# Cross-attention and FFN block: one gate bank of 64 rows, decay matrix by column tiles, constants made on chip, fillers and a new order

**Profiler page.** One profiled execution on the slowest core, in us unless ns is written; L12 is line 12 of the kernel. 1 busy time (PEld: TensorE's weight loads), 2 busy tenths in 40 slices (PEclk: granted clock), 3 DMA queues, 4 the chain that ended last, 5 costly groups with the idle time before them and its releaser, 6 DMA issues.

```text
span 70.9 us, 1868 instructions; the slowest of 8 cores (67.6 to 70.9 us)
## 1 busy us (share of the span) xinstructions
PE 55.4 (78%) x640; PEld 39.3 (55%) x640; DVE 52.4 (74%) x177; ACT 45.7 (64%) x123; POOL 38.4 (54%) x66
## 2 busy tenths in 40 slices
PE   4997069999995799999961207999989939799960
PEld 1332037999893578987940104574445516787950
DVE  2970669900499379788999996279999999999730
ACT  5111095860889479873389999857789846897610
POOL 6300089992007100859996996007790998999000
PEclk9999965558999999999999855579999999999999
DMA  0977998000000000000000000000000000002222
GB/s 0 218 163 174 308 293 333 26 9 0 0 9 0 0 5 5 9 0 0 9 0 0 5 0 0 0 0 0 0 0 0 0 0 0 5 9 74 74 76 72
DMA packets 1881, 3.33 MB, mean 47 GB/s; under 512 B 208, under 2 KB 1104, under 8 KB 1872
## 3 DMA queue, kind: packets, MB, share of 16 engines
q1 hardware_dynamic: 1872, 3.21, 15.8%
HBM read 2.69 MB, written 0.52 MB: 45 GB/s over the span
## 4 chain that ended last, share of the span: by engine, by line
PE 37%; POOL 20%; issue 12%; DVE 10%; DMA 8%; ACT 6%; POOLq 1%; SPq 1%; DVEq 0%; ACTq 0%
DMA x_all<-x 8%; PE ps L1080 6%; PE ps_logits L1094 6%; PE ps L980 6%; POOL x L394 4%; PE ps_logits L963 4%; PE ps L1123 3%; POOL wall L387 3%; PE ps L993 3%; POOL x L399 3%; POOL wy L381 2%; POOL hq L429 2%; POOL xg L407 2%; PE ps_logits L1123 2%; POOL xq L413 2%
## 5 line engine op out<-in xcount | busy, mean ns | idle before, releaser
L421 POOL TENSOR_TENSOR hg<-hs,hw 128x352 bf16<-128x352 f32 x7 | 6.4, 933 | 2.5 <-DVE hs L882 2.0
L1080 PE MATMUL ps<-wT,xqT 128*128 128x352 f32 x16 | 6.9, 531 | 0.5 <-ACT xqT L579 0.5
L1094 PE MATMUL ps_logits<-wT,xqT 128*128 128x352 f32 x14 | 6.0, 522 | 1.3 <-DVE hs L882 1.2
L780 DVE SCALAR_TENSOR_TENSOR C<-ps_logits,D 128x512 f32<-128x512 f32 x8 | 5.3, 690 | 1.9 <-ACT D L519 1.6
L344 POOL TENSOR_SCALAR kTm<-ctx_T,pk 128x1024 f32<-128x1024 f32 x1 | 2.9, 2852 | 6.7 <-DMA ctx_T<-ctxT 6.7
L954 PE MATMUL ps_logits<-warm 128*128 128x512 bf16 x14 | 5.7, 591 | 1.1 <-DVE warm L662 1.1
L381 POOL TENSOR_TENSOR wy<-wall,ww 128x384 f32<-128x384 f32 x3 | 3.2, 1081 | 6.0 <-DVE wall L906 6.0
L519 ACT ACTIVATE D<-ps 128x512 f32<-128x512 f32 x8 | 4.8, 596 | 2.4 <-PE ps L1029 2.2
L429 POOL TENSOR_TENSOR hq<-hg,hsz 128x352 f32<-128x352 bf16 x7 | 5.4, 785 | 0.1
L407 POOL TENSOR_TENSOR xg<-xs,xw 128x256 bf16<-128x256 f32 x4 | 2.9, 728 | 4.5 <-ACT xw L575 4.5
L853 DVE SCALAR_TENSOR_TENSOR ps_logits<-ps_logits,rstd,silu 128x352 f32<-128x352 f32 (+1 forms) x7 | 3.9, 566 | 1.8 <-ACT silu L586 1.7
(11 more groups left out here) (139 smaller groups left out, 166.9 us busy)
## 6 DMA issues: line engine op xcount, KB each, us to landing
cb<-c SPq DMA_DIRECT2D x1, 832.0 KB, 9.2
wall<-wts SPq DMA_DIRECT2D x1, 576.0 KB, 7.6
x_all<-x SPq DMA_DIRECT2D x2, 256.0 KB, 4.3
ctx_T<-ctxT SPq DMA_DIRECT2D x2, 256.0 KB, 6.2
out<-out_sb SPq DMA_DIRECT2D x3, 128.0 KB, 1.8
cw<-centre SPq DMA_DIRECT2D x1, 128.0 KB, 6.2
out<-out_sb SPq DMA_DIRECT2D x2, 64.0 KB, 1.6
pk<-pack SPq DMA_DIRECT2D x1, 64.0 KB, 2.5
```

Of the source, the lines that this page charges most:

```text
L421: g.tensor_tensor(hg[t % RING][:, cut], hs[t % RING][:, cut], hw[t % RING][:, cut], ALU.subtract).then_inc(s_hg, 1)
L780: v.scalar_tensor_tensor(out=C[t % RING][:].rearrange("p a b s -> p a (b s)"), in0=lgs[:, :, (t % 4) * 2 * S:(t % 4 + 1) * 2 * S], scalar= ...
L1080: te.matmul(GG[t][:, 0:I], xqT[:, t, :], wT[:, 0, 0:I], start=True, stop=True).then_inc(s_gate, 1)
L1094: te.matmul(GU[t][:, 0:I], xqT[:, t, :], wT[:, 1, 0:I], start=True, stop=True).then_inc(s_up, 1)
```

**Timings so far.**

| | before |
|---|---|
| time, median of 3 runs | 72.64 us (72.51 to 74.13) |
| the profiled execution: time | 72.66 us |
| the profiled execution: span of its slowest core | 70.9 us |
| PE busy (matmul) | 55.4 us, 78% |
| DVE busy | 52.4 us, 74% |
| ACT busy | 45.7 us, 64% |
| POOL busy | 38.4 us, 54% |
| mean granted TensorE clock, slowest core | 0.904 |
| DMA moved | 3.33 MB, of it the bf16 constants 832 KB by the page |

**Task.**

```python
def mlstm(q, k, v, ig, fg):                      # per batch element and head: S=64, DH=16, 8 heads
    cs = cumsum(log_sigmoid(fg))
    log_D = where(tril, cs[s] - cs[t] + ig[t], -inf)
    m = max(log_D, axis=t)
    C = (q @ (k / sqrt(DH)).T) * exp(log_D - m)
    return (C / (maximum(abs(sum(C)), exp(-m)) + EPS)) @ v
def attention(q, c):                             # k = v = c; the gates are linear in [q, c, c]
    ig, fg = concat(q, c, c) @ igate + ib, concat(q, c, c) @ fgate + fb
    return head_layernorm(mlstm(q, c, c, ig, fg)) * outnorm
def fp4_linear(x, w):                            # both quantised to FP4 in blocks of 16
    return fp4_quant_dequant(x) @ fp4_quant_dequant(w).T
x = x + attention(layernorm(x), ctx)
z = layernorm(x)
x = x + fp4_linear(silu(fp4_linear(z, w_gate)) * fp4_linear(z, w_up), w_down)
```

**Change tried.**

- The two gates share one bank: rows 0 to 63 are f, rows 64 to 127 are i, each row once. The gate steps are two, not four. Everything made from the gates has 64 partitions.
- The decay sum is one scan per batch element of a pair that adds `fm` and subtracts `lg`.
- log D of a tile is built by 2 matmuls of 512 columns (mask), 4 of 256, 8 of 128 and 4 of 256, each with an output of 64 partitions. The selection (`pick`) and mask (`hide`) are made by GpSimd; the 832 KB of bf16 constants are no longer loaded. ScalarE no longer places the parts by head (`place_a`, `place_a2`) and VectorE no longer spreads the maximum (`max_row`); ScalarE makes two casts.
- `mask_k` is cut in halves: the first by ScalarE and VectorE, the second by GpSimd. VectorE copies half of qT.
- x is loaded as the first two transfers; the centring matrix travels in the pack, the output norm row with the weights.
- 11 opening matmuls keep the clock warm, not 14. After the second and the third `turn_weights`, 8 filler matmuls of 512 columns each are put (`keep_busy`).
- The lists of steps of all engines have a new order.

```diff
-        GF, GI = ps[5][:, 0:P], ps[6][:, 0:P]
+        GATE = ps[5][:, 0:P]
+        GF, GI = GATE[0:S], GATE[S:P]
...
-        VC = [ps[3], ps[4]]
+        VC = [ps[6], ps[4]]
...
-        BUSY = ps[2]
+        BUSY = ps[0]
...
             sp.dma_start(x_all[:, 0:4, :], x[:, 0:4, :]).then_inc(s_x[0], 16)
+            sp.dma_start(x_all[:, 4:8, :], x[:, 4:8, :]).then_inc(s_x[1], 16)
             sp.dma_start(pk[:], pack).then_inc(s_pack, 16)
-            sp.dma_start(x_all[:, 4:8, :], x[:, 4:8, :]).then_inc(s_x[1], 16)
             sp.dma_start(ctx_T[:, 0:TOK // 2], ctxT[:, 0:TOK // 2]).then_inc(s_ctx[0], 16)
             sp.dma_start(ctx_T[:, TOK // 2:TOK], ctxT[:, TOK // 2:TOK]).then_inc(s_ctx[1], 16)
-            sp.dma_start(cw[:], centre).then_inc(s_centre, 16)
-            sp.dma_start(wall[:], wts).then_inc(s_w, 16)
-            sp.dma_start(cb[:].bitcast(U16), c16).then_inc(s_c16, 16)
+            sp.dma_start(wall_wn[:], wts).then_inc(s_w, 16)
...
+            def row_picks(_):
+                pool.wait_ge(s_ident, 2)
+                g.tensor_tensor(pick[:], ident[:, 0:S], ident[:, S:P], ALU.add).then_inc(s_pick, 1)
+            def hidden_steps(_):
+                g.memset(hide[:], 0.0).then_inc(s_hide, 1)
+                pool.wait_ge(s_hide, 1)
+                g.affine_select(hide[:], hide[:], [[1, S]], ALU.is_ge, MASKED, 0, -1).then_inc(s_hide, 1)
...
-            def place_a(h2):
-            def place_a2(h2):
+            def a_part1(_):
+                act.wait_ge(s_pd, 1)
+                a.activation(p01[S:P], pd[:], ACT.Copy).then_inc(s_p1, 1)
+            def max_part1(_):
+                act.wait_ge(s_nd, 1)
+                a.activation(n01[S:P], nd[:], ACT.Copy).then_inc(s_n1, 1)
...
-            def log_sigmoid(_):
-            def decay(_):
+            def decay(b2):
+                half = slice(b2 * S, (b2 + 1) * S)
                 dve.wait_ge(s_fm, 1)
                 dve.wait_ge(s_lg, 1)
-                v.tensor_tensor(lf[:], fm[:], lg[:], ALU.subtract).then_inc(s_lf, 1)
-                v.tensor_tensor_scan(cs[:], keep[:].rearrange("p b s -> p (b s)"), lf[:], 0.0, ALU.mult, ALU.add
-                                     ).then_inc(s_cs, 1)
+                v.tensor_tensor_scan(cs[:, half], fm[:, half], lg[:, half], 0.0, ALU.add, ALU.subtract).then_inc(s_cs, 1)
...
-            def max_part1(_):
-            def max_row(_):
...
             def log_d(t):
                 wait(pe, s_exp, t - 1)
-                pair = asel[:, t * A4:(t + 1) * A4].unsqueeze(2).broadcast_to([P, A4, S])
+                for h2 in range(H2):
+                    te.matmul(LD[t][S * h2:S * h2 + S, :].rearrange("p (g s) -> p g s", s=S), pick[0:S],
+                              hide[:].unsqueeze(1).broadcast_to([S, 2 * A4, S]), start=True, stop=False)
+                out_of = LD[t][:].rearrange("p (a b s) -> p a b s", a=A4, b=2)
+                picks = pick[:, t * NH:(t + 1) * NH].rearrange("p (a h) -> p a h", h=H2)
                 for b2 in range(2):
-                    te.matmul(dst, a01[:, b2 * P:(b2 + 1) * P], pair, start=True, stop=False)
-                    te.matmul(dst, a2m[:, b2 * P:(b2 + 1) * P], rowm[:, t * A4 * S:(t + 1) * A4 * S],
-                              start=False, stop=False)
-                    mm = te.matmul(dst, sel1[:, t * P:(t + 1) * P], row1[:, :, b2, :], start=False, stop=True)
+                    for h2 in range(H2):
+                        te.matmul(out_of[S * h2:S * h2 + S, :, b2, :], p01[:, b2 * S:(b2 + 1) * S],
+                                  picks[:, :, h2].unsqueeze(2).broadcast_to([P, A4, S]), start=False, stop=False)
+                for a4 in range(A4):
+                    for h2 in range(H2):
+                        te.matmul(LD[t][S * h2:S * h2 + S, a4 * P:(a4 + 1) * P],
+                                  picks[:, a4, h2:h2 + 1].broadcast_to([P, S]), n01[:], start=False, stop=False)
+                for b2 in range(2):
+                    for h2 in range(H2):
+                        mm = te.matmul(out_of[S * h2:S * h2 + S, :, b2, :], p2[:, b2 * S:(b2 + 1) * S],
+                                       picks[0:S, :, h2].unsqueeze(2).broadcast_to([S, A4, S]), start=False, stop=b2 == 1)
                 mm.then_inc(s_logd, 1)
...
             def keep_busy(count):
-                pe.wait_ge(s_wev, 2)
+                pe.wait_ge(s_c, T)
                 for _ in range(count):
                     te.matmul(BUSY[:], warm[:], warm[:].unsqueeze(1).broadcast_to([P, 4, P]), start=True, stop=True)
...
-                    (keep_warm, 14), (turn_q, 0), (turn_q, 1), (centre_v, 0), (gates, 0), (gates, 1), (gates, 2),
-                    (gates, 3), (logits, 0), (centre_v, 1), (logits, 1), (logits, 2), (logits, 3), (log_d, 0),
+                    (keep_warm, 11),
+                    (turn_q, 0), (turn_q, 1), (centre_v, 0), (gates, 0), (gates, 1), (logits, 0), (centre_v, 1),
+                    (logits, 1), (logits, 2), (logits, 3), (log_d, 0), (log_d, 1), (log_d, 2), (log_d, 3),
...
+                    (sums, 7), (turn_weights, 0), (turn_weights, 1), (keep_busy, 8), (turn_weights, 2), (keep_busy, 8), (x_turn, 0),
```

More of the change, by code:

```diff
@@ L44 @@
 TO_ZERO = 1.0 + 2.0 ** -22
-ONE_BF16 = 0x3F80
 PK = {}
 at = 0
-for name, width in (("gk", 3 * G1), ("head", H2), ("row_h2", H2), ("a4", A4), ("bias", 2), ("asel", T * A4 // 2)):
+for name, width in (("gk", 3 * G1), ("head", H2), ("bias", 2), ("centre", P)):
     PK[name] = slice(at, at + width)
     at += width
[L53 to L60, removed]
+PACK = at
 LEAST = 1e-12 * LN_EPS ** 0.5
@@ L67, with xattn_ffn @@
 WZ = 160
-GATES = ((0, 0), (0, 1), (1, 0), (1, 1))
-def xattn_ffn(nc, x, ctxT, centre, pack, c16, wts, out):
+def xattn_ffn(nc, x, ctxT, pack, wts, out):
     with ExitStack() as ctx:
@@ L81, in xattn_ffn @@
         ctx_T = sb("ctx_T", [P, TOK])
-        cw = sb("cw", [P, 2, P])
-        cmat, wn_row = cw[:, 0], cw[:, 1]
         pk = sb("pk", [P, PACK])
-        cb = sb("cb", [P, C16], BF16)
-        wall = sb("wall", [P, WB, BLK])
+        wall_wn = sb("wall_wn", [P, WB + XB, BLK])
+        wall, wn_row = wall_wn[:, 0:WB], wall_wn[:, WB:WB + XB].rearrange("p b d -> p (b d)")
         small = sb("small", [P, 2])
-        keep = sb("keep", [P, 2, S])
-        drop = sb("drop", [P, 2, S])
-        head_mask, row_mask, a4_mask = pk[:, PK["head"]], pk[:, PK["row_h2"]], pk[:, PK["a4"]]
+        drop = sb("drop", [S, 2, S])
+        head_mask, cmat = pk[:, PK["head"]], pk[:, PK["centre"]]
         ident = sb("ident", [P, P])
-        f_bias, i_bias = pk[:, PK["bias"]][:, 0:1], pk[:, PK["bias"]][:, 1:2]
-        asel = pk[:].bitcast(BF16)[:, 2 * PK["asel"].start:2 * PK["asel"].stop]
+        pick = sb("pick", [P, S], BF16)
+        hide = sb("hide", [S, S], BF16)
+        f_bias, i_bias = pk[0:S, PK["bias"]][:, 0:1], pk[0:S, PK["bias"]][:, 1:2]
         gk = pk[:, PK["gk"]].rearrange("p (c g) -> p c g", c=3)
@@ L106, in xattn_ffn @@
         shift1 = sb("shift1", [P, T])
[L109 to L116, removed]
+        fm = sb("fm", [S, P])
+        fab = sb("fab", [S, P])
+        eg = sb("eg", [S, P])
+        lg = sb("lg", [S, P])
+        cs = sb("cs", [S, P])
+        av = sb("av", [S, P])
+        mx = sb("mx", [S, P])
         warm = sb("warm", [P, P], BF16)
@@ L209, in xattn_ffn @@
         s_st1, s_mv1, s_ln1, s_rstd1 = sem("ln1_stats"), sem("ln1_mean_var"), sem("ln1_log"), sem("ln1_rstd")
-        s_q, s_qtr, s_qev = sem("q_normalised"), sem("q_transposed"), sem("qT_copied")
-        s_km = sem("k_masked")
+        s_q, s_qtr = sem("q_normalised"), sem("q_transposed")
+        s_qev = [sem(f"qT_copied{r}") for r in range(2)]
+        s_kma, s_kmd, s_kmp = sem("k_masked_by_scalar"), sem("k_masked_by_vector"), sem("k_masked_by_pool")
         s_ident, s_wzz, s_wz = sem("identity_made"), sem("gate_weights_zeroed"), sem("gate_weights_spread")
         s_sh1, s_qact = sem("ln1_shift"), sem("q_normalised_by_scalar")
-        s_gf, s_gi = sem("f_by_row"), sem("i_by_row")
-        s_fab, s_eg, s_lg, s_lf = sem("abs_f"), sem("exp_f"), sem("log1p_f"), sem("log_sigmoid_f")
+        s_gates = sem("gates_by_row")
+        s_pick, s_hide = sem("row_picks_made"), sem("hidden_steps_made")
+        s_fab, s_eg, s_lg = sem("abs_f"), sem("exp_f"), sem("log1p_f")
         s_cs, s_a, s_mx = sem("decay_summed"), sem("a_made"), sem("running_max_made")
@@ new lines, in _ @@
+                    (copy_weights, 0), (copy_weights, 1), (magic_x, 0), (ln2_rstd, 1), (square_x, 1),
+                    (copy_weights, 2), (magic_x, 1), (centre_x, 4), (centre_x, 5), (ln2_log, 2), (ln2_log, 3),
+                    (centre_x, 6), (centre_x, 7), (ln2_rstd, 2), (ln2_rstd, 3), (copy_xqT, 0), (silu_table, 0),
+                    (square_x, 2), (square_x, 3), (silu_gate, 0), (silu_gate, 1), (magic_x, 2), (copy_xqT, 1),
+                    (magic_x, 3), (silu_gate, 2), (copy_xqT, 2), (square_h, 0), (square_h, 1), (magic_h, 0),
@@ new lines, in _ @@
```

(105 more changed lines are left out.)

192 lines of the change are left out of this document (66 added, 126 removed).

**After the run.** Run time went down by 5.7%.

The changed kernel takes 68.41 us (median of 4 runs, 68.34 to 68.78), the kernel before 72.59 us beside it. The ratio is 0.943, 95% interval 0.939 to 0.947: faster by 4.2 us.

The account below looks back on a forecast made before the run. Serial chain bounds the opening, TensorE without idle time the decay matmuls, VectorE the rest. Sum: 4.0 + 0.4 - 1.8 + 1.2 = 3.8 us less, 72.6 to 68.8 us, range 66.7 to 71.6.

Parts of the forecast that it names:

- the shorter stretch to the first decay matrix: Serial stretch ahead of the first decay matrix: fewer gate matmuls and VectorE steps make the first log D ready some 4.0 us sooner.
- the early x: Opening: loading x ahead of the pack may give another 0.4 us, called a guess.
- the fillers: Gap of 38.0 to 42.5 us: if the clock holds, about half of VectorE's idle time behind it returns, 1.2 us.
- the dearer log D: Decay matmuls: a tile costs 0.88 us instead of 0.66 if output halves run side by side; eight tiles add 1.8 us.
- The gates: Gate products, 3.98 us of the chain: half of the matmuls go, so about 2.0 us goes at the same pace.
- The chain behind the gates: VectorE ahead of log D: log-sigmoid subtraction, maximum's cast and spreading leave its chain; with waits between them, 2.0 us.
- the strongest way to end slower: Decay matmuls: output halves do not overlap, a tile costs 1.76 us, eight add 8.8 us, kernel ends near 75.8 us.
- The new order: Instruction order: taken as neutral, with no term in the sum.

**Why the prediction came out right.**

The forecast was 68.8 us against 68.41 measured. Each mechanism that it named is there, but its sum had four terms and each was off in size: the shorter stretch to the first decay matrix gave 2.85 us and not 4.0, the early x 2.65 and not 0.4, the fillers about 1.9 and not 1.2, and the dearer log D cost 3.15 and not 1.8. The misses went both ways, so how near the total came is in part luck.

**Main cause.** The 4.2 us come from two plain things and less from the arithmetic: the opening starts earlier because both halves of x are loaded ahead of the pack and the gate weights are ready for it, and 16 filler matmuls keep TensorE's clock up through the gap ahead of the FFN. The kernel before with only these edits (x first, gate weights spread ahead of masking k, fillers) took 69.54 us beside 72.37, ratio 0.960; the full change 68.41 us beside 72.59, ratio 0.943. So about two thirds of the gain, 2.8 us of 4.2, need none of the new gate and log D arithmetic. With the fillers alone taken out of the changed kernel it took 70.3 us; with the pack put back between the halves of x alone, 69.7 us.

**The serial stretch to the first decay matrix (forecast 4.0 us sooner).** The first exponential of log D came 5.5 us sooner, median of the cores. 2.65 us of that are there at the start of the gates and belong to the next point. The stretch itself gave 2.85: 0.95 up to the forget gate and 1.9 from there to the first exponential.

The gates were forecast at 2.0 and gave 0.95, for two reasons. The 3.98 us in the old chain were 96 of the 128 gate matmuls, the ones that the forget gate waited for, and 64 stand there now: a third of them went, not half. And the 3.98 came from the slowest core, which ran at a granted clock of 0.58 from 13.9 to 16.8 us; on the median core first gate matmul to forget gate took 2.9 us and takes 2.0 now.

The chain behind the gates was forecast at 2.0 and holds. From ScalarE's first step on the forget gate to the last operand of log D it took 5.76 us and takes 3.72. It was the removed and shortened steps and not a shorter queue: in the kernel before, VectorE was idle when the forget gate came, for 1.96 us on core 1, and took it up 0.4 us behind ScalarE's first step on every core, as it does in the changed kernel (start us, us, instruction, and in brackets the idle time before it and what ended it):

```profile
16.93 0.35 DVE L694 TENSOR_SCALAR fm<-ps,pk 128x128 f32<-128x128 f32 x1 [1.96 <-ACT fab L482]
```

With that, TensorE took over: in the changed kernel it has no wait between the gates and the last log D on any core, and its own logits and centring matmuls, listed ahead of log D, end when the operands come. A still shorter chain should win nothing there; that is argued, not tried.

**x first (forecast 0.4 us, called a guess).** This was the mis-sized term that helped most. The first transpose of q moved by 1.7 us for the place of the transfer alone. The two halves are normalised as one piece of work: the LayerNorm shift of the first half stood behind the statistics of the second on VectorE, so TensorE's first step waited for the second half as well. And it needed its partner: with x first alone on the kernel before, seven of eight cores waited up to 1.78 us for the gate weights, behind GpSimd's masking of k, and no gain in the time could be seen. I had not looked at what would end last behind x.

**The price of log D (forecast 1.8 us).** This was the mis-sized term that hurt. The halves of 64 output rows do run side by side, so the strongest way to end slower (16 times 0.11 = 1.76 us a tile) did not come: two mask matmuls of 512 columns take 0.21 us, what one would take. But a tile takes 1.12 us, not 0.88. The difference of 0.24 is two changes between products that use 64 rows of the array and products that use 128, at 0.12 us each. With the four matmuls of the first parts of `a` left out of every tile, the next 128-row group, the maximum, went from 0.22 to 0.34 us and took the cost over, which shows that it belongs to the change of shape. So a tile costs 0.46 us more than the old 0.66, eight tiles 3.7, and the stretch from the first exponential to the last head sum grew from 11.25 to 14.40 us, 3.15 more.

**The fillers (forecast 1.2 us).** The mechanism held and the size was 1.9 us. Without them TensorE works 0.52 us in the 4 us ahead of the FFN, then the granted clock is 0.50 for the next 4 us and VectorE runs short of work. With them the clock stays at 1.00. From the first transpose of x to the last output sum the kernel took 26.45 us before, 24.4 after, and 26.15 after without fillers.

**The new order (forecast neutral).** In the FFN it is nearly that: with the old lists there the kernel took 68.3 to 69.3 us, and the stretch 24.8 us in place of 24.4. In the opening it is not neutral once x is early: the gate weights stood behind the masking of k, and the forget gate's first step on VectorE behind the weight maxima.

The terms as they were measured at the median core: 5.5 - 3.15 + 0.5 (last head sum to first transpose of x) + 2.05 = 4.9 us. The time fell by less, 4.2 us, because the time is that of the slowest core: its last output sum came 1.05 us behind the median before and 1.65 us behind it after. The slowest core after is the one that ran most of its opening at half pace; the last section shows it.

**What to carry to other kernels.**

Before pricing an earlier load, follow every operand of the next step: an earlier x alone moved the gates by 1.15 us, and with the gate weights early too by 2.85. Before halving a row of a chain, count how many of its instructions the change removes ahead of the next step, and on which core and at which clock it was taken. Two matmuls of 64 output rows each run side by side and cost what one does, but keep products that use the same number of rows of the array together, since each change cost 0.12 us here. Where TensorE idles for microseconds ahead of a stretch that feeds the bounding engine, a few dead matmuls are cheap, and their gain shows on that engine behind the stretch and not at its first instruction.

**What the runs showed of the hardware.**

**A granted clock of 1.00 that the matmuls did not have.** The slowest core of after reads 1.000, and it is 3.1 us slower than core 1, which reads the same. Spans and granted clocks of the cores of after:

```profile
core 0: 66.7 us, clock 1.000
core 1: 63.6 us, clock 1.000
...
core 3: 65.3 us, clock 0.974
```

The transposes of q of core 0 and then of core 1, same kernel, same execution: duration in ns, least, median, most; first and last start us.

```profile
L942 PE MATMUL ps_logits<-ident,q_tok x8: 417/432/477, 6.9 to 9.2; 128*128 128x128 f32 x8
```

```profile
L942 PE MATMUL ps_logits<-ident,q_tok x8: 272/286/328, 6.4 to 8.3; 128*128 128x128 f32 x8
```

In the kernel before, on core 6, these transposes took a median of 436 ns at a granted clock of 0.50 in the row of that stretch (columns as in the tables of busy time):

```profile
L963 PE MATMUL ps_logits<-ident,q_tok x8: 421/436/477, 9.6 to 11.6; 128*128 128x128 f32 x8
```

```profile
9.50:12.00 2.50, 2.45 (x10) 1.50 (x10) 2.36 (x6) 1.75 (x5) 2.50 (x2) 0.50 0.94 335
```

So core 0 ran them at the 1.2 GHz level though its row says 1.00, and the gates too: 421 ns each for the first half of them. The same program on eight cores thus has different openings: core 1 never ran these steps slow, core 3 for part of them, core 0 for nearly all. From the first transpose of q to the forget gate core 1 took 5.15 us and core 0 7.73. The page "TensorE: Matmul & The Clock Gate" of the Trainium skill says in Part 1 that the throttled state is the default, which fits an opening whose first stretch has no record of its own; that the row shows 1.00 there for want of a record is my inference.

The three opening matmuls that the change saves may be what this costs. In the two kernels that load x first and keep 14 of them (the kernel before with x first alone, and with the three edits) 15 of 16 cores ran the transposes at a median of 286 to 288 ns. In the changed kernel and the three that differ from it only behind this point, all with 11, 19 of 32 cores had a median above 300 ns. Core 0 of the kernel before with the three edits, beside the 432 ns of core 0 above:

```profile
L963 PE MATMUL ps_logits<-ident,q_tok x8: 272/287/332, 6.9 to 8.6; 128*128 128x128 f32 x8
```

These kernels differ in more than that number, and the changed kernel with 14 was not tried, so this is a lead and not shown.

**A busy TensorE at half clock for 20 us.** In one execution of the changed kernel without the first four matmuls of `a` per tile, core 7 took 71.6 us where the other cores took 62.8 to 65.5. Busy time by stretch of that core:

```profile
20.00:30.00 10.00, 10.00 (x143) 7.78 (x141) 4.16 (x12) 4.88 (x15) 4.73 (x6) 0.50 0.01 2
30.00:40.00 10.00, 10.00 (x123) 7.44 (x120) 5.57 (x21) 4.01 (x13) 3.94 (x6) 0.50 0.01 3
```

TensorE is shown busy all of the 20 us and the granted clock is 0.50. In another of the six executions of this kernel core 3 took 72.8 us at a mean granted clock of 0.813. Why these cores stayed there is open. The times of both executions are left out above; the chain of core 1 and the figure of seven cores for this kernel come from the first.
